# A conditional projection and a gated MLP with per-sample adapters: channels of W on the partitions, 512 tokens moving

## What was changed

The tokens are worked in two units of 512 (U = 2). In gate and up a tile of 128 columns of W is the loaded weight, and 512 tokens move; the result has hidden columns on the partitions, as the down product wants them. The first layer gives x1 already turned. The ranks of all 8 adapters are computed for every token (8 x 16 = 128 rows, in split form, `rank_in`), and a mask of the samples' indices zeroes the others' rows; B is loaded once, as one table, and takes three products a tile in place of two. x is added in the down product by a turned copy (`residual`). The weights of gate and up are split tile by tile. A and B are no longer gathered; A_down and the down part of B still are.

Functions and places left out of the diff: the loads, constants and copies that feed these, ScalarE's split of each A_down gather (`ad_round`), which now stands in its order behind the copy of the previous group's result (`final`), and VectorE's rest of it (`ad_rest`).

```diff
+    U = 2
+    GU = G // U
+    TOK = GU * P
...
+    L0_AFTER = {0: (4, 5), 2: (6, 7)}
+    RANKS_AFTER = {1: 2, 3: 3}
...
-            def x1_turn(g):
...
-            def xa_turn(g):
...
-            def hidden_turn(q):
...
+                ps = x1T_ps(g)
+                for k in range(K):
+                    mm = pe.matmul(ps[:, k], x_by_k[:, k], w0_diag[:, g % GU], start=True, stop=True)
+                mm.then_inc(x1T_done, 1)
...
+            def rank_in(h):
+                if h >= 2:
+                    pe.wait_ge(h_ready, KK - 3 + h)
+                ps = xt_ps(h)
+                at = half(h)
+                pe.wait_ge(x1_hi_ready, 2 * (h + 1))
+                for m in range(2):
+                    pe.wait_ge(a_hi_ready, m + 1)
+                    for k in range(K):
+                        pe.matmul(ps[:, m], a_hi[:, m, k].rearrange("p n r -> p (n r)"), xs_hi[:, k, at],
+                                  start=(m == 0 and k == 0), stop=False, skip_group_check=True)
+                pe.wait_ge(x1_lo_ready, 2 * (h + 1))
+                for m in range(2):
+                    for k in range(K):
+                        pe.matmul(ps[:, m], a_hi[:, m, k].rearrange("p n r -> p (n r)"), xs_lo[:, k, at],
+                                  start=False, stop=False, skip_group_check=True)
+                for m in range(2):
+                    pe.wait_ge(a_lo_ready, m + 1)
+                    for k in range(K):
+                        mm = pe.matmul(ps[:, m], a_lo[:, m, k].rearrange("p n r -> p (n r)"), xs_hi[:, k, at],
+                                       start=False, stop=(k == K - 1), skip_group_check=True)
+                mm.then_inc(xt_done, 1)
...
+                if u == 0:
+                    pe.wait_ge(w_hi_ready, 2 * t + m + 1)
+                for k in range(K):
+                    pe.matmul(ps, w_hi[:, m, t, k], xs_hi[:, k], start=(k == 0), stop=False)
+                for k in range(K):
+                    pe.matmul(ps, w_hi[:, m, t, k], xs_lo[:, k], start=False, stop=False)
+                if u == 0:
+                    pe.wait_ge(w_lo_ready, 2 * t + m + 1)
+                for k in range(K):
+                    pe.matmul(ps, w_lo[:, m, t, k], xs_hi[:, k], start=False, stop=False)
...
+                pe.matmul(ps, b_hi[:, m, t], xt_hi[:, m], start=False, stop=False)
+                pe.matmul(ps, b_hi[:, m, t], xt_lo[:, m], start=False, stop=False)
+                pe.matmul(ps, b_lo[:, m, t], xt_hi[:, m], start=False, stop=True
+                          ).then_inc((gate_done, up_done)[m], 1)
+            def tile(j):
+                main(j, 0)
+                ranks(j, 0)
+                main(j, 1)
+                ranks(j, 1)
...
+                by_k = y_ps[g % 2][:, out_cols(g)].rearrange("q (p k) -> q k p", k=K)
+                for k in range(K):
+                    pe.matmul(by_k[:, k], xT[:, g, k], ident[:], is_transpose=True,
+                              start=(k == 0), stop=False, skip_group_check=True)
...
+            x1_out(0)
+            x1_hi(0)
+            x1_out(1)
+            x1_hi(1)
+            a_round()
+            x1_out(2)
+            x1_hi(2)
+            x1_out(3)
+            x1_hi(3)
+            weight_hi(0, 0)
+            ranks_hi(0)
+            weight_hi(1, 0)
+            b_round(0)
+            ranks_hi(1)
+            weight_hi(0, 1)
+            weight_hi(1, 1)
+            b_round(1)
...
-            l0(0)
-            l0(1)
-            x1_turn(0)
-            x1_turn(1)
-            rank_in(0)
+            warm(WARM)
+            l0(0)
+            warm(WARM_MORE)
+            l0(1)
+            warm(WARM_MORE)
+            rank_in(0)
+            l0(2)
+            l0(3)
+            rank_in(1)
+            def next_set(g):
+                for n in L0_AFTER.get(g, ()):
+                    l0(n)
+                if g in RANKS_AFTER:
+                    rank_in(RANKS_AFTER[g])
+            for j in range(KK):
+                tile(j)
+            down(0, range(KK)).then_inc(down_done, 1)
+            next_set(0)
+            for g in range(1, G - 1):
+                if g == GU:
+                    main(KK, 0)
+                    rank_turn(g - 1)
+                    ranks(KK, 0)
+                    main(KK, 1)
+                    rank_out(g - 1)
+                    ranks(KK, 1)
+                    for j in range(KK + 1, J):
+                        tile(j)
+                    down(g, range(KK)).then_inc(down_done, 1)
+                else:
+                    down(g, range(3))
+                    rank_turn(g - 1)
+                    down(g, range(3, 6))
+                    rank_out(g - 1)
+                    down(g, range(6, KK)).then_inc(down_done, 1)
+                    next_set(g)
...
+            def ranks_place(h):
+                dve.wait_ge(xt_done, h + 1)
+                if h == 0:
+                    dve.wait_ge(dve_step, 5)
+                dve.tensor_tensor(xt[:, h % 2].rearrange("p m (s c) -> p m s c", s=HS),
+                                  xt_ps(h).rearrange("p m (s c) -> p m s c", s=HS),
+                                  table_own[:, h * HS:(h + 1) * HS].unsqueeze(1).unsqueeze(3)
+                                  .to_broadcast([P, 2, HS, C]), ALU.mult).then_inc(xt_ready, 1)
...
+            x1_lo(0)
+            x1_lo(1)
+            a_rest()
+            table_mask()
+            x1_lo(2)
+            x1_lo(3)
+            ranks_place(0)
+            weight_lo(0, 0)
+            ranks_lo(0)
+            weight_lo(1, 0)
+            ranks_place(1)
+            b_rest(0)
+            ranks_lo(1)
+            weight_lo(0, 1)
+            weight_lo(1, 1)
+            b_rest(1)
+            diagonal(dve, 4, adapters(ENG.DVE, 4))
+            for j in range(KK):
+                hidden(j)
+                if j + 2 < KK:
+                    weight_lo(0, j + 2)
+                    weight_lo(1, j + 2)
+                    b_rest(j + 2)
+                if j == 2:
+                    diagonal(dve, 6, adapters(ENG.DVE, 6))
+                if j >= KK - 2:
+                    wd_rest(j - (KK - 2))
+                    ad_rest(j - (KK - 2))
+                    bd_rest(j - (KK - 2))
+                hidden_lo(j)
+            for u in range(U):
+                if u:
+                    rank_place(GU - 1)
+                    ranks_place(RANKS_AFTER[GU - 1])
+                    ranks_lo(RANKS_AFTER[GU - 1])
```

More of the change, by code:

```diff
@@ L37, in cond_resid_kernel @@
     KK = NC * T
-    Q = G * NC
     LR = SG * R
     WX = 2 * LR + D
-    WARM = 9
-    assert 2 * LR == P and SG * C == P and 2 * R == C and BW == 2 * I + D
+    U = 2
+    GU = G // U
+    TOK = GU * P
+    HT = TOK // 2
+    HS = HT // C
+    H = 2 * U
+    J = U * KK
+    WARM, WARM_MORE = 9, 3
+    TAIL = 3
+    assert SG * C == P and 2 * R == C and 2 * LR == P and N * R == P and TOK == CH and G == 8 and KK == 8
+    L0_AFTER = {0: (4, 5), 2: (6, 7)}
+    RANKS_AFTER = {1: 2, 3: 3}
     with ExitStack() as ctx:
@@ L55, in cond_resid_kernel @@
         idx_i = sb("idx_i", [1, S], I32)
-        own = sb("own", [P, 2 * SG])
+        idx_all = sb("idx_all", [P, S], I32)
+        own = sb("own", [P, SG])
+        row = sb("row", [P, 1], I32)
+        row_n = sb("row_n", [P, 1], I32)
+        row_bit = sb("row_bit", [P, 1], I32)
+        table_own = sb("table_own", [P, S])
+        is_lo = sb("is_lo", [P, 1])
+        sign_lo = sb("sign_lo", [P, 1])
         act_warm = sb("act_warm", [P, 1])
         ident = sb("ident", [P, P])
+        pe_warm = sb("pe_warm", [P, P])
@@ new lines, in cond_resid_kernel @@
+        x_sb = sb("x_sb", [P, GU, D])
+        xT = sb("xT", [P, G, K, P])
+        xs_hi = sb("xs_hi", [P, K, TOK], F32R)
+        xs_lo = sb("xs_lo", [P, K, TOK], F32R)
+        a_raw = sb("a_raw", [P, 2, N, K, R])
+        a_hi = sb("a_hi", [P, 2, K, N, R], F32R)
+        a_lo = sb("a_lo", [P, 2, K, N, R], F32R)
+        xt = sb("xt", [P, 2, 2, HT])
+        xt_hi = sb("xt_hi", [P, 2, TOK], F32R)
+        xt_lo = sb("xt_lo", [P, 2, TOK], F32R)
+        w_raw = sb("w_raw", [P, NC, 2, K, CH])
@@ L80, in cond_resid_kernel @@
+        w_lo = sb("w_lo", [P, 2, KK, K, P], F32R)
+        w_hi = sb("w_hi", [P, 2, KK, K, P], F32R)
+        b_raw = sb("b_raw", [P, NC, 2, CH])
+        b_lo = sb("b_lo", [P, 2, KK, P], F32R)
+        b_hi = sb("b_hi", [P, 2, KK, P], F32R)
+        bd_raw = sb("bd_raw", [P, GU, D])
         bd_grp = sb("bd_grp", [P, 2, D], F32R)
@@ L135, in cond_resid_kernel @@
         ident_ready = sem("ident_ready")
+        row_ready = sem("row_ready")
+        own_ready = sem("own_ready")
+        zero_ready = sem("zero_ready")
+        w0_one_ready = sem("w0_one_ready")
         warm_ready = sem("warm_ready")
[L137 to L140, removed]
+        consts_ready = sem("consts_ready")
+        diag_ready = [sem(f"diag_ready{i}") for i in range(2)]
         x1T_done = sem("x1T_done")
[L142 to L151, removed]
```

(238 more changed lines are left out.)

647 lines of the change are left out of this document (153 added, 494 removed).

## The program it belongs to

```python
x = x + einsum('bct,bcd->bdt', x, weights[idx])      # 32x32 mix of a sample's rows
gate = x @ Wg + (x @ Ag[idx]) @ Bg[idx]              # 256 -> 1024, rank 16
up   = x @ Wu + (x @ Au[idx]) @ Bu[idx]
h    = silu(gate) * up
x = x + h @ Wd + (h @ Ad[idx]) @ Bd[idx]             # 1024 -> 256, rank 16
```

## Where the time went without the edit

| what | value |
|---|---|
| time, median of 3 runs | 128.37 us (126.51 to 129.39) |
| profiled execution, its own time | 126.51 us |
| its span in the trace | 124.6 us |
| PE busy | 117.0 us, 94% of the span, 646 instructions |
| DVE, ACT, POOL busy | 79.4, 60.3, 22.3 us |
| DMA | 15.74 MB, mean 126 GB/s |
| chain that ended last | PE 76%, SPq 9%, DMA 8%, issue 2%, ACT 1%, DVE 1% |

### One profiled run, no edit

The page is one execution under the profiler, slowest core; times in us unless marked ns, Lnnn a source line. Parts: engine busy times, 40 slices in busy tenths (PEclk is TensorE's granted clock), DMA queues, the critical chain, the costliest instruction groups (busy, mean ns, idle before and its releaser), DMA issues.

```text
span 124.6 us, 2299 instructions
## 1 busy us (share of the span) xinstructions
PE 117.0 (94%) x646; PEld 101.9 (82%) x646; DVE 79.4 (64%) x162; ACT 60.3 (48%) x106; POOL 22.3 (18%) x71
## 2 busy tenths in 40 slices
PE   6999399969999999999999999999999999999991
PEld 6847287769888898989898888989898989898890
DVE  2475797996869596777368663949274838432531
ACT  4065758766971836454281709181554354304200
POOL 2322006992540017000502000030000000000000
PEclk9999999999999999999999999999999999999999
DMA  3999999999318549485312524072000001000101
GB/s 55 366 282 297 305 313 276 263 262 241 88 42 236 139 123 238 116 239 140 112 56 60 154 71 141 3 191 61 5 30 12 0 0 42 0 5 0 42 0 42
DMA packets 10717, 15.74 MB, mean 126 GB/s; under 512 B 1874, under 2 KB 5074, under 8 KB 10706
## 3 DMA queue, kind: packets, MB, share of 16 engines
q1 hardware_dynamic: 10418, 15.21, 45.2%
q10 hardware_dynamic: 288, 0.39, 1.0%
HBM read 14.55 MB, written 1.05 MB: 125 GB/s over the span
## 4 chain that ended last, share of the span: by engine, by line
PE 76%; SPq 9%; DMA 8%; issue 2%; ACT 1%; DVE 1%
DMA b_raw<-in_B_all 8%; PE y_ps L589 7%; PE y_ps L592 7%; PE y_ps L590 7%; PE hT_ps L570 5%; PE up_ps L519 5%; PE gate_ps L515 5%; PE gate_ps L519 5%; PE gate_ps L527 5%; PE up_ps L527 5%; PE up_ps L515 5%; SPq L244 4%; PE gate_ps L536 3%; PE gate_ps L535 3%; PE up_ps L535 3%; PE up_ps L536 3%
## 5 line engine op out<-in xcount | busy, mean ns | idle before, releaser
L397 ACT ACTIVATE sg<-gate_ps 128x512 f32<-128x512 f32 x16 | 9.5, 595 | 41.2 <-PE gate_ps L536 41.2
L756 DVE SCALAR_TENSOR_TENSOR b_grp<-b_raw,is_lo,b_grp 128x1024 fp32r<-128x1024 f32 x16 | 20.5, 1279 | 2.8 <-ACT b_grp L377 2.8
L784 DVE TENSOR_TENSOR hT_lo<-hT_ps,hT_hi 128x512 fp32r<-128x512 f32 (+1 forms) x16 | 10.7, 671 | 17.5 <-ACT hT_hi L404 17.5
L377 ACT ACTIVATE b_grp<-b_raw,sign_lo 128x1024 fp32r<-128x1024 f32 x16 | 18.5, 1155 | 3.1 <-DMA b_raw<-in_B_all 3.1
L589 PE MATMUL y_ps<-wdx,hT_hi 128*128 128x320 f32 x60 | 19.4, 323 | 0.0
L322 POOL COPY ad_grp<-ad_raw 128x128 f32 x32 | 13.5, 463 | 28.4 <-DVE wdx L761 18.6
L592 PE MATMUL y_ps<-wdx,hT_lo 128*128 128x320 f32 x60 | 18.6, 310 | 0.0
L590 PE MATMUL y_ps<-wdx,hT_hi 128*128 128x320 f32 x60 | 18.5, 309 | 0.0
L792 DVE TENSOR_TENSOR h<-up_ps,sg 128x512 f32<-128x512 f32 x16 | 11.1, 691 | 9.8 <-issue 8.0
L311 POOL COPY a_grp<-a_raw 128x64 f32 x32 | 8.3, 303 | 30.9 <-PE side_ps L497 24.8
L515 PE MATMUL up_ps<-w_hi,xs_hi 128*128 128x512 f32 x32 | 11.6, 444 | 0.0
(11 more groups left out here) (103 smaller groups left out, 207.9 us busy)
## 6 DMA issues: line engine op xcount, KB each, us to landing
b_raw<-in_B_all SPq DMA_DIRECT2D x64, 128.0 KB, 2.8
x_sb<-in_x SPq DMA_DIRECT2D x4, 256.0 KB, 8.0
w_raw<-in_Wg SPq DMA_DIRECT2D x2, 512.0 KB, 6.3
w_raw<-in_Wu SPq DMA_DIRECT2D x2, 512.0 KB, 8.1
wd_raw<-in_Wd SPq DMA_DIRECT2D x2, 512.0 KB, 11.1
bd_raw<-in_B_all SPq DMA_DIRECT2D x32, 32.0 KB, 2.0
out_dram<-out_sb SPq DMA_DIRECT2D x8, 128.0 KB, 1.8
ad_raw<-in_A_down SPq DMA_DIRECT2D x1, 512.0 KB, 9.8
```

The source lines that it names most:

```text
L377: act.activation(b_part(b_grp[:, g % 2], c), b_part(b_raw[:, g % 2], c), ACT.Copy, scale=sign_lo[:]).then_inc(b_hi_ready, 1)
L756: dve.scalar_tensor_tensor(out=rows, in0=b_part(b_raw[:, g % 2], c), scalar=is_lo[:], in1=rows.bitcast(F32), op0=ALU.mult, op1=ALU.add).th ...
L784: dve.tensor_tensor(hT_lo[:, q % 2, ts], hT_at(q, ts), hT_hi[:, q % 2, ts].bitcast(F32), ALU.subtract).then_inc(hT_lo_ready, 1)
```

## Forecast, written ahead of the run

TensorE was taken to bound the kernel, busy 117.0 of 124.6 us; with its product sum nearly unchanged, gaps decide: about 3 us net, slightly less on the median, giving 130.5 us, 8 times in 10 between 126.0 and 134.0.

## On the chip

Change in run time: +4.0%.

The changed kernel takes 130.84 us in the median (130.31 to 131.84); the kernel before takes 127.44 us beside it (125.44 to 129.39). The ratio is 1.0396, with a 95% interval of 1.0264 to 1.0527: slower. Two of the four executions of the kernel before (128.37 and 129.39 us) were in a slower state and are left out of the ratio, which goes by the other two (126.51 and 125.44 us) and so stands for about 5.0 us, not the 3.4 us between the medians. The profiled execution took 131.84 us and spans 130.0 us; the three others span 128.5, 128.9 and 129.2 us.

A forecast was written before the change was run, and what follows sets the result against it.

The forecast's parts named there:

- about 3 us net: Whole kernel: 2 us at the start plus 3.4 us of later waits, against some 2.4 us of gaps that go.
- way to the other side: Whole kernel: starting splits overlap better, later gaps close, TensorE runs almost unbroken, ending near 125 us; faster by over 2%: 0.2.
- The equal load: TensorE's sum of products hardly moves: 12.9 us of turns and old rank-ins go, 13.1 us of products come in.
- The head: Start: four groups copied and split before the first product, second half's ranks before the first B product; about 2 us later.
- The later waits: First unit's turn to down 0.8 us, second unit's ranks 0.8, groups 6 and 7 0.9 each: 3.4 us.
- 2.4 us of old waits: Gaps in the kernel before that go, since gathers no longer hold TensorE up: some 2.4 us.

## Review

### Why the prediction was right

The forecast was about 130.5 us, slower, on the grounds that TensorE's work would not shrink and that new waits would cost about 3 us net. Measured: 130.84 us against 127.44, 3.4 us more between the medians, and about 5.0 us by the ratio of 1.0396. Direction and mechanism held. That 130.5 came within 0.3 us is in part luck: the net cost was 4 to 5 us, not 3, and the forecast counted up from a median of 128.37 us, while the executions that the ratio goes by took 126.51 and 125.44 us. Slower by over 2% was its likeliest outcome, at 0.43.

The main cause: the change leaves TensorE's load about as it was and puts new waits into its order of work, 5.2 us behind the head where the kernel before has 2.3, and a head 1.7 us further behind. With only the order on ScalarE, VectorE and TensorE changed, and every product kept, the kernel took 126.02 us, level with the kernel before (ratio 1.0022, 0.9981 to 1.0063). With one further wait closed it took 124.06 us (0.9803, 0.9698 to 0.9908). So the slowdown lies in the order of work and not in a larger load; this is also the forecast's way to the other side (few waits left, about 125 us), which came only by reordering. Which layout is the faster with both in their best order is not shown: the kernel before kept its own waits, 2.06 us at its first B product and about 2.3 us later.

The equal load. The forecast set 64 turns of h (7.5 us), the turns of the ranks and the old rank products, 12.9 us, against 32 third B products (7.5) and 48 rank products of 256 columns (5.6), 13.1 us. Both large terms were measured: leaving out the third B products took 7.3 us off at a like clock, and 64 idle turns put back added 7.35 us between medians of two chips, 6.2 us by the ratios, and 7.2 us by the 0.45 us that four take in the timeline. The rank products cost 0.48 us for four, 5.8 us for all. This is the main reason why a change that halves the DMA bytes and frees VectorE for 16 us gains no time: hardly any of that was on TensorE's path. The largest wait that went is 1.17 us at 24.5 us, at the end of a gather of B that took 9.68 us to land.

The head. The forecast put TensorE's work 2 us behind, with a wait at the first B product for the second half's ranks. The wait came there, 2.10 us, and by 17.43 us TensorE had done about 6.0 us of first-layer, rank and main products, where the kernel before had done about 7.7 (counted from the two timelines at each product's pitch). The price behind it was off: the splits were all counted at 0.42 us, while those that read W and B, 256 columns at every fourth element, took 0.65 us on ScalarE and 0.60 us on VectorE.

The later waits. Forecast: 0.8 us at the first unit's turn to down, 0.8 at the second unit's ranks, 0.9 at each of groups 6 and 7, 3.4 in all. Measured: 0.47, 0.93, 0.87 and 0.88, or 3.2 us. Two were missed: 1.10 us at group 3, where the turn of the ranks waits because VectorE first splits the ranks of the next unit, and 0.95 us at the end, where the last turn stands behind all of the last products. Against them the forecast let 2.4 us of old waits go; the kernel before has about 2.3 us of them after 17.4 us, so that term holds.

Against the two missed waits, 2.05 us, stands a gain that was not foreseen: products of 512 columns follow at 0.227 us in the new tiles, 0.232 before, which is about 1.4 us over the 288 products of gate and up; why it is so was not tried. With the head's 1.7, the waits' 5.2 - 2.3 and the load's 0.2 the measured terms come to 3.4 us at full clock, where the spans differ by 3.9 to 4.6 us (128.5 to 129.2 against 124.6). So the terms fit by sum better than one by one, and 0.5 to 1.2 us have no place.

### What to carry to other kernels

Ahead of a change of layout, write down TensorE's products by their pitch on both sides: work saved on engines that TensorE does not wait for is worth little, and a table in place of a gather can cost TensorE what the turns cost. Then walk each engine's order at the seams (first tile, change of unit, last group) and ask what stands ahead of the one short copy that TensorE needs next; here six such places, put right by order alone, were 6.8 us between the medians (130.84 and 124.06), and 5.9% by the ratios. A wait closed at one product can move to the next one in order (0.93 us became 1.44 us), so read the list again after each edit.

### What the runs showed of the hardware

The clock. In the profiled execution of the changed kernel the granted clock of TensorE was 1.00 until 18 us, 0.62 and 0.53 in the next two windows of 2 us, and 1.00 again from 22 us: from 2.4 to 1.2 GHz and back. Ahead of the fall TensorE had waited about 1.3 us at 11 us and 2.10 us at 15 us. Seven pitches of 0.42 to 0.43 us in place of 0.23, and a slower pair ahead of them, cost about 1.5 us, and the span was 130.0 us against 128.5 to 129.2 us at full clock. In 11 of the 18 executions of the three kernels with that second wait uncut the mean granted clock was 0.980 to 0.987, and in the other seven 1.0; with the wait cut to about 0.7 us it was 0.993 or more in all 23 executions of the four kernels that have this. The Trainium skill, "TensorE: Matmul & The Clock Gate", section "HAM oscillation — how this bites in real kernels", says that pauses between matmuls let the clock fall to half; the trace agrees as to the level (0.53 in one stretch of 2 us), and the counts of 11 in 18 and 0 in 23 agree as to the cause, though the pauses of the page's example are longer than these. Why the same program kept the full clock in three of its four executions stays open.

Strided splits. On ScalarE a rounding copy of 128x256 took 0.417 us from contiguous data and 0.650 us from every fourth element; on VectorE the subtraction took 0.427 and 0.604 us. The Trainium skill, "SBUF — State Buffer", section "Door 1: The DMA port swizzle (why `[64,N]` ≈ `[32,N]`)", says that accesses which leave a 16-byte line each time pay a penalty. Every fourth float32 is such a step, and the trace agrees with a penalty of 0.23 and 0.18 us; no run changed the step alone.
